# The causal mask of the numerators: zeros written by GpSimd instead of a mask product on TensorE

## The chip, the cores and the metric

One core of a Trainium2 chip. The metric is the device time of the kernel in microseconds (us), median of the runs; the profile is one execution of the same program. A measurement of this kernel tells differences of about 2% from no change.

## What is computed

Eight sequences of 1024 tokens, 256 channels, 16 heads of 16 channels, all in f32. Each goes through two attention layers and one layer of experts:

```python
# layer 0: rotated queries and keys for the numerators, plain ones for the denominators
attn_num = exp(q_rot @ k_rot.T / 4)
attn_den = sum(exp(q @ k.T / 4), axis=-1)            # over all keys, no mask
attn = where(causal == 0, 0.0, attn_num / attn_den)
y = attn @ v;  x1 = x + y @ w_out.T + b_out
# layer 1: latent keys and values, causal softmax
scores = where(causal, q @ k.T / 4, -inf);  attn = softmax(scores);  out = (attn @ v) @ Wo.T
# then a top-1 choice of 4 experts per token, each 256 -> 1024 -> 256
```

## The kernel before, in words

`build_sequences` does the attentions of all sequences, `build_experts` (not touched) the experts afterwards. Keys lie on the partitions and queries on the columns. A head's 1024 queries are two halves of 512, and each half meets its key blocks of 128: `STEPS` lists (half, key block, first query column, width), 4 steps for half 0 with widths 512, 384, 256, 128, and 8 for half 1, with 512 four times and then 512, 384, 256, 128. So 8 of 12 steps begin at the diagonal, and in these the first 128 columns of each head are the triangular block. Four heads make a group, four groups a sequence: 48 steps per attention.

Of one step there are these items. **num**: for each head a product of keys and queries into a PSUM slot (L726) and, on a diagonal step, a second matmul that adds the identity times a mask of 0 and -1e30 to the first 128 columns (L730); ACT then takes the exponential of the slot into the SBUF buffer `prob` (L830). A step up to 256 wide is one part of four heads, a wider one two parts of two heads. There are three slots (`SLOTS`), given out in the order of the items; a slot that is still being read makes PE wait. **den** (first attention only): the plain scores of 128 queries with all keys (L738), whose exponential ACT sums (L837); 128 per attention. **pv**: the product of `prob` with the values into `o_bank` (L770), issued one step after its num; it waits for ACT's exponentials. `prob` has two buffers. **ot** turns and divides the result (L783, DVE). **max** (second attention only): the row maxima of the masked scores (L752, its mask product L755, DVE's reduction L1068), which are subtracted by three more rows of the stacked operands before the group's exponentials.

Every engine runs the same list of items in order, written out by hand: `attention` gives the order of a step's own items and spreads the side work (items of the neighbouring stages, each with a step from which it is due) among them. Every engine's program goes through the list and takes what is its own; they meet by semaphores. The start (`items_of_start`) does the first attention of sequence 0 and the first projections of the next; each of seven passes of the loop (`items_of_loop`) does the first attention of one sequence, with the end of the sequence before (`finish`) and the second projections (`project_second`) beside it, then the second attention, with the next sequence's first projections beside it; `items_of_end` does the last second attention, where the residual stands ahead of the attention.

GpSimd has two kinds of items before the change: **proj**, the product of a projection with the cosine table (L868), and **residual** (step 13 of the first attention), for which it waits until the whole sequence of x (1 MB, issued by SP at L486) has landed and then adds the bias (L857); DVE's `op` at step 16 waits for that. SP issues in item order too: the router's results of the sequence before (L552, L554, item `rows` at step 12), the stacked operands of a later group (item `group`, L465, 9 or 18 DMAs; it waits for the pv of the second but last step of the last group that used the buffer), and then xs.

Of the kernel before, what the change touches and what calls it, by code (L numbers as in the profile page):

```python
# [13 lines left out]
P = 128  # L14
# [9 lines left out]
GROUP = 4  # L24
# [6 lines left out]
MASKED = -1e30  # L31
# [10 lines left out]
BF16 = mybir.dt.bfloat16  # L42
# [184 lines left out]
            + second_attention(0, []) + alone(finish(0)))  # L227


class Plan:  # L230


# [2 lines left out]
    def __init__(self, items):  # L235
        self.items = items

        def number(test):
            return {x: n for n, x in enumerate(x for x in items if test(x))}

        self.slot = number(lambda x: x[0] in self.USE_SLOT)
        self.bank = number(lambda x: x[0] in ("ot", "mx"))
        self.pv = number(lambda x: x[0] == "pv")
        self.half = number(lambda x: x[0] == "pv" and closes(x[2]))
        self.unit = number(lambda x: x[0] == "proj")
        self.swap = number(lambda x: x[0] == "swap")
        self.cosine = number(lambda x: x[0] == "cosine")
        self.job = number(lambda x: x[0] == "split" and x[4] == 1)
        self.root = number(lambda x: x[0] == "root")
        self.normed = number(lambda x: x[0] == "norm" and x[2] == 1)  # L250
        self.pick = number(lambda x: x[0] == "pick")
        self.mx = number(lambda x: x[0] == "mx")
        self.getx = number(lambda x: x[0] == "getx")
        self.residual = number(lambda x: x[0] == "residual")
        self.table = number(lambda x: x[0] == "table")
        self.rows = number(lambda x: x[0] == "rows")
        self.at = {x: n for n, x in enumerate(items)}

        self.stacked, self.maxed, count, mcount = {}, {}, [0, 0], [0, 0]
        for x in items:  # L260
            if x[0] == "group":
                count[x[2] % 2] += 18 if x[1] == 0 else 9
                self.stacked[x[1:]] = count[x[2] % 2]
            if x[0] == "maxrow":
                mcount[x[1] % 2] += 1
                self.maxed[x[1:]] = mcount[x[1] % 2]
        self.stack_total, self.max_total = count, mcount
# [23 lines left out]
def build_sequences(nc, x, wqkv, wout, bout, norms, wq, wdkv, wuk, wuv, wo, lnp, gate, gate_b,  # L291
# [5 lines left out]
    with ExitStack() as ctx:  # L297
        def sb(name, shape, dt=F32):
            return ctx.enter_context(nc.sbuf_tensor(name, shape, dt))

        def sem(name):
# [19 lines left out]
        perm_sb = sb("perm_sb", [P, 2, P])  # L321
        idf = sb("idf", [P, P])
        idb = sb("idb", [P, P], BF16)
        mask_sb = sb("mask_sb", [P, 2, P], BF16)
        table_sb = sb("table_sb", [P, 2, T])


# [33 lines left out]
        s_const = sem("s_const")  # L361
        values_padded = sem("values_padded")
        ones_written = sem("ones_written")
        slot_filled = [sem(f"slot_filled{i}") for i in range(SLOTS)]
        slot_drained = [sem(f"slot_drained{i}") for i in range(SLOTS)]
        v_step = sem("v_step")
# [18 lines left out]
        rows_out = sem("rows_out")  # L385
        in_loop = ([v_step, x_landed, residual_landed, table_landed, normed, bias_added,
                    cos_done, rot_done, split_done, onehot_ready, pv_done, o_drained, t_filled, t_drained,
                    max_split, max_out, rows_out] + slot_filled + slot_drained + parts_out + stack_in + max_in)


        consts = [(wqkv_sb, wqkv), (idf, ident_f), (idb, ident_b), (mask_sb, mask_b), (perm_sb, perm)]
# [29 lines left out]
        def run(items, b, starts=False):  # L421
# [32 lines left out]
            with nc.Block(no_gpsimd_drain=True) as block:  # L454
# [121 lines left out]
                def _(pe):  # L576
# [89 lines left out]
                    for item in items:  # L666
# [35 lines left out]
                        elif kind == "num":  # L702
# [1 line left out]
                            g, i = divmod(s, NSTEP)  # L704
                            half, kb, lo, w = STEPS[i]
                            heads = GROUP // SCORE_SLOTS[i]
                            diagonal = lo == kb * P
                            rows_ = STACK + PARTS * a
                            if i == 0 and part == 0:
                                if a == 0 and (a, g, q) in plan.stacked:  # L710
# [11 lines left out]
                            for k in range(heads):  # L722
                                j = heads * part + k
                                at = k * (2 * HALF // heads)
                                dst = slot[:, at:at + w]
                                last = nc.tensor.matmul(  # L726
                                    dst, head(turned, g % 2, 1, j, rows_)[:, kb * P:(kb + 1) * P],
                                    head(turned, g % 2, 0, j, rows_)[:, lo:lo + w], start=True, stop=not diagonal)
                                if diagonal:
                                    last = nc.tensor.matmul(dst[:, 0:P], idb[:], mask_sb[:, 0, :],  # L730
                                                            start=False, stop=True)
                            give(item, last)
                        elif kind == "den":
                            g, j, qb = item[2:5]
# [6 lines left out]
                        elif kind == "max":  # L741
                            g, j, qb = item[2:5]
                            if j == 0 and qb == 0:

                                pe.wait_ge(stack_in[g % 2], 16 * plan.stacked[(1, g, q)])
                            slot = take(item)
                            w = (qb + 1) * P
                            for k in range(2 if w <= HALF else 1):
                                lhs = head(turned, g % 2, 0, j + k, STACK)[:, qb * P:(qb + 1) * P]
                                for at in range(0, w, HALF):  # L750
                                    end = min(at + HALF, w)
                                    nc.tensor.matmul(slot[:, k * HALF + at:k * HALF + end], lhs,  # L752
                                                     head(turned, g % 2, 1, j + k, STACK)[:, at:end],
                                                     start=True, stop=end < w)
                                last = nc.tensor.matmul(slot[:, k * HALF + w - P:k * HALF + w], idb[:],  # L755
                                                        mask_sb[:, 1, :], start=False, stop=True)
                            give(item, last)
                        elif kind == "pv":
                            a, s = item[1:3]
                            g, i = divmod(s, NSTEP)  # L760
                            half, kb, lo, w = STEPS[i]

                            for k in range(SCORE_SLOTS[i]):
                                wait_drained(pe, ("num", a, s, k, q))
                            n = sum(m < plan.pv[item] for m in (plan.pv[k] for k in plan.half))
                            if kb == 0 and n >= 1:

                                pe.wait_ge(o_drained, n)
                            for j in range(GROUP):
                                last = nc.tensor.matmul(  # L770
                                    o_bank[32 * j:32 * j + HD + 1, lo - half * HALF:HALF],
                                    vs[a][:, kb, GROUP * g + j, :],
                                    prob[:, plan.pv[item] % 2, j * HALF:j * HALF + w],
                                    start=kb == 0, stop=closes(s), tile_position=(0, 32 * j))
                            last.then_inc(pv_done, 1)
                        elif kind == "ot":
                            a, g, half = item[1:4]
                            n = plan.half[("pv", a, NSTEP * g + (3 if half == 0 else NSTEP - 1), q)]
                            pe.wait_ge(o_drained, n + 1)
                            if plan.bank[item] >= 1:  # L780
                                pe.wait_ge(t_drained, plan.bank[item])
                            for i in range(4):
                                last = nc.tensor.transpose(t_bank[:, i * P:(i + 1) * P],  # L783
                                                           o_sb[:, n % 2, i * P:(i + 1) * P], idf[:])
                            last.then_inc(t_filled, 1)
                        elif kind == "mx":

                            wait_drained(pe, ("max", 1, item[2], GROUP - 1, TT - 1, q))
                            if plan.bank[item] >= 1:
                                pe.wait_ge(t_drained, plan.bank[item])  # L790
                            nc.tensor.transpose(t_bank[0:GROUP * TT, 0:P], maxes[:, :], idf[:]).then_inc(t_filled, 1)
# [60 lines left out]
                def _(pool):  # L852
                    for item in items:
# [5 lines left out]
                        elif kind == "proj":  # L859

                            n = plan.unit[item]
                            wait_drained(pool, item)
                            tables = plan.last_before(lambda k: k[0] == "table", item)
                            pool.wait_ge(table_landed, 32 * (plan.table[tables] + 1))
                            if n >= 1:

                                pool.wait_ge(rot_done, n)
                            nc.gpsimd.tensor_tensor(cosq, qs[n % 2], table_sb[:, 0, :], ALU.mult).then_inc(cos_done, 1)  # L868


                @block.vector
# [645 lines left out]
```

## Time and profile before

| | us |
|---|---|
| median of 3 runs | 4740.36 (4738.74 to 12269.93) |
| span of the profiled execution | 4740.0 |

The three runs are 4738.74, 4740.36 and 12269.93. The profile gives, for one execution, the busy time of each engine (PE matmuls, PEld weight loads, DVE VectorE, ACT ScalarE, POOL GpSimd, SP the DMA issuer), groups of instructions by kernel line, the timeline, and what ended each idle stretch of an engine. "<-" in brackets names the releaser. PEclk is the granted share of TensorE's full clock.

### The profile page before, as it was taken

The page shows a single profiled execution, that of the slowest core. Times are in us where ns is not written, and L with a number is a line of the kernel's source. Part 1 is how long each engine was busy: PE and PEld are TensorE (multiplying, and loading weights), DVE is VectorE, ACT ScalarE, POOL GpSimd, SP SyncE. Part 2 cuts the span into 40 slices and gives each one's busy share as a digit, 9 for nine tenths or more (in the row PEclk, how much of TensorE's full clock was granted, in tenths as well). Part 3 has the DMA queues.
Part 4 walks back from the last instruction along what each step waited for, and adds up shares of the span by engine and source line. Part 5 has one row for each costly group of instructions (what it writes and reads, how often), then busy time and mean ns, then how long its engine had stood idle before and what let it go on. Part 6 is the DMA issues. An engine that isn't in the chain of part 4 may idle for free. (4 is left out here: it accounts for less than half of the span.)

```text
span 4740.0 us, 58354 instructions
## 1 busy us (share of the span) xinstructions
PE 3735.1 (79%) x21740; PEld 1782.1 (38%) x21741; DVE 2234.8 (47%) x3777; ACT 2394.6 (51%) x3653; POOL 407.4 (9%) x290
## 2 busy tenths in 40 slices
PE   4878887888788778877887788778877576198889
PEld 2223333433343333333333343334333333176556
DVE  4433565356535643564356435643565554022222
ACT  1868743874487448744874487448733032011111
POOL 1000000000000000000000000000000100522222
PEclk8989998999899989998999899989998788599999
DMA  5434224322532253224322531343133221211111
GB/s 126 94 81 84 60 53 107 79 59 54 116 76 52 63 113 70 52 59 110 75 54 63 109 79 46 68 108 81 47 70 78 55 42 50 85 44 46 39 42 39
DMA packets 195793, 335.04 MB, mean 71 GB/s; under 512 B 30926, under 2 KB 67919, under 8 KB 194272
## 3 DMA queue, kind: packets, MB, share of 16 engines
q1 hardware_dynamic: 184768, 305.12, 29.0%
q0 software_dynamic: 10752, 26.26, 1.8%
q8 instruction: 174, 2.85, 0.3%
q14 instruction: 99, 0.81, 0.1%
HBM read 221.27 MB, written 110.58 MB: 70 GB/s over the span
## 5 line engine op out<-in xcount | busy, mean ns | idle before, releaser
L830 ACT ACTIVATE prob<-slot 128x1024 f32<-128x1024 f32 (+2 forms) x1280 | 1183.5, 938 | 1376.6 <-PE slot L730 894.8
L837 ACT ACTIVATE slot<-slot 128x1024 f32<-128x1024 f32 x1024 | 1044.9, 1021 | 80.2 <-PE slot L738 80.2
L726 PE MATMUL slot<-turned 99*128 99x512 bf16 (+6 forms) x3072 | 803.5, 337 | 296.0 <-issue 89.3
L1068 DVE TENSOR_REDUCE maxes<-slot 128x1 f32<-128x768 f32 (+7 forms) x768 | 704.0, 954 | 316.9 <-PE slot L755 313.7
L738 PE MATMUL slot<-plain 96*128 96x512 bf16 x2048 | 626.6, 398 | 123.9 <-ACT slot L837 67.3
L770 PE MATMUL o_bank<-prob,vs 128*17 128x512 f32 (+3 forms) x6144 | 678.5, 516 | 19.0 <-ACT o_sb L848 8.7
L752 PE MATMUL slot<-turned 96*128 96x512 bf16 (+3 forms) x1536 | 425.7, 357 | 218.7 <-DMA turned<-head_parts 137.3
L726 PEld LDWEIGHTS slot<-turned 96*128 96x128 bf16 (+1 forms) x3072 | 280.8, 100 | 745.1 <-issue 262.9
L730 PE MATMUL slot<-mask_sb,idb 128*128 128x128 bf16 x2048 | 402.6, 225 | 0.0
L868 POOL TENSOR_TENSOR tmp<-tmp,table_sb 128x1024 f32<-128x1024 f32 x68 | 166.4, 2447 | 2647.3 <-ACT tmp L813 1638.3
L752 PEld LDWEIGHTS slot<-turned 96*128 96x128 bf16 x1536 | 133.0, 105 | 509.3 <-DVE maxes L1068 164.3
L738 PEld LDWEIGHTS slot<-plain 96*128 96x128 bf16 x2048 | 152.2, 100 | 448.2 <-ACT slot L837 182.4
L1404 ACT ACTIVATE hst<-ht_ps 128x1024 f32<-128x1024 f32 x68 | 69.6, 1024 | 443.2 <-PE ht_ps L1356 443.2
L1346 PE MATMUL h_ps<-w_sb,xgt 128*128 x544 | 253.4, 610 | 0.0
L1365 PE MATMUL y_ps<-w_sb,hst 128*128 x1088 | 246.2, 379 | 4.8 <-ACT hst L1404 4.8
L1417 DVE TENSOR_TENSOR hs<-h_ps,b_sb 128x1024 f32<-128x1024 f32 x68 | 83.3, 1224 | 344.9 <-PE h_ps L1346 344.9
L755 PE MATMUL slot<-mask_sb,idb 128*128 128x128 bf16 x1024 | 241.6, 244 | 0.0
L968 DVE CAST parts<-tmp 128x1024 bf16<-128x1024 f32 x104 | 105.2, 1011 | 275.8 <-ACT tmp L813 161.7
L1365 PEld LDWEIGHTS y_ps<-w_sb,hst 128*128 128x128 f32 x1088 | 206.4, 190 | 60.8 <-issue 36.2
L730 PEld LDWEIGHTS slot<-mask_sb,idb 128*128 128x128 bf16 x2048 | 206.5, 101 | 25.6 <-issue 17.5
L770 PEld LDWEIGHTS o_bank<-prob,vs 128*17 128x17 f32 x6144 | 104.4, 96 | 268.6 <-issue 220.4
L837 ACT ACTIVATION_READ_ACCUMULATOR slot<-slot 128x1 f32 x1024 | 198.1, 193 | 0.0
(143 smaller groups left out, 3575.0 us busy)
## 6 DMA issues: line engine op xcount, KB each, us to landing
head_parts<-parts SPq DMA_DIRECT2D x312, 256.0 KB
turned<-head_parts SPq DMA_DIRECT2D x455, 128.0 KB, 7.7
plain<-head_parts SPq DMA_DIRECT2D x231, 128.0 KB, 6.9
turned<-head_parts SPq DMA_DIRECT2D x65, 384.0 KB, 5.9
turned<-head_parts SPq DMA_DIRECT2D x65, 256.0 KB, 5.7
plain<-head_parts SPq DMA_DIRECT2D x33, 384.0 KB, 4.7
xs<-in_x SPq DMA_DIRECT2D x10, 1024.0 KB, 17.5
rows<-xn SPq DMA_DIRECT2D x9, 1024.0 KB, 4.3
```

Of the source, the lines that this page charges most:

```text
L726: last = nc.tensor.matmul(dst, head(turned, g % 2, 1, j, rows_)[:, kb * P:(kb + 1) * P], head(turned, g % 2, 0, j, rows_)[:, lo:lo + w], s ...
L730: last = nc.tensor.matmul(dst[:, 0:P], idb[:], mask_sb[:, 0, :], start=False, stop=True)
L738: last = nc.tensor.matmul(slot[:, cols], head(plain, g % 2, 0, j, STACK)[:, qb * P:(qb + 1) * P], head(plain, g % 2, 1, j, STACK)[:, cols] ...
L752: nc.tensor.matmul(slot[:, k * HALF + at:k * HALF + end], lhs, head(turned, g % 2, 1, j + k, STACK)[:, at:end], start=True, stop=end < w)
L755: last = nc.tensor.matmul(slot[:, k * HALF + w - P:k * HALF + w], idb[:], mask_sb[:, 1, :], start=False, stop=True)
L770: last = nc.tensor.matmul(o_bank[32 * j:32 * j + HD + 1, lo - half * HALF:HALF], vs[a][:, kb, GROUP * g + j, :], prob[:, plan.pv[item] % 2 ...
L830: nc.scalar.activation(dst.rearrange("p (h n) -> p h n", h=heads)[:, :, 0:w], slot[:].rearrange("p (h n) -> p h n", h=heads)[:, :, 0:w], A ...
L837: nc.scalar.activation(slot[:], slot[:], ACT.Exp, scale=SCALE, accum_out=sums[:, qb, h:h + 1]).then_inc(drained(item), 1)
L868: nc.gpsimd.tensor_tensor(cosq, qs[n % 2], table_sb[:, 0, :], ALU.mult).then_inc(cos_done, 1)
L1068: nc.vector.reduce_max(maxes[:].rearrange("p (j t) -> p j t", t=TT)[:, j:j + heads, qb], slot[:].rearrange("p (h n) -> p h n", h=heads)[:, ...
L1346: last = nc.tensor.matmul(h_ps[:, half * HALF:(half + 1) * HALF], xgt[:, k % 2, c * P:(c + 1) * P], w.rearrange("p e n -> p (e n)"), start ...
L1365: last = nc.tensor.matmul(y_ps[k % 2][:, 0:D], hst[:, k % 2, c, :], w.rearrange("p e n -> p (e n)"), start=c == 0, stop=c == HC - 1)
```

## The change

On diagonal steps the mask product and its use of `mask_sb` go. GpSimd instead takes, after the last part's exponential of a diagonal step, the first 128 columns of the four heads in `prob` and keeps an element where query >= key (`affine_select`: value = -partition + column >= 0), else writes 0.0, in place. pv waits for that (`masked`) besides the exponentials. The mask product of the maxima (L755) stays, with a mask tensor of its own half only.

```diff
+def diagonal(s):
+    half, kb, lo, w = STEPS[s % NSTEP]
+    return lo == kb * P
...
+        self.masked = number(lambda x: x[0] == "num" and diagonal(x[2]) and x[3] == SCORE_SLOTS[x[2] % NSTEP] - 1)
...
-        mask_sb = sb("mask_sb", [P, 2, P], BF16)
+        mask_sb = sb("mask_sb", [P, P], BF16)
...
                                 last = nc.tensor.matmul(
                                     dst, head(turned, g % 2, 1, j, rows_)[:, kb * P:(kb + 1) * P],
-                                    head(turned, g % 2, 0, j, rows_)[:, lo:lo + w], start=True, stop=not diagonal)
-                                if diagonal:
-                                    last = nc.tensor.matmul(dst[:, 0:P], idb[:], mask_sb[:, 0, :],
-                                                            start=False, stop=True)
+                                    head(turned, g % 2, 0, j, rows_)[:, lo:lo + w], start=True, stop=True)
...
                             for k in range(SCORE_SLOTS[i]):
                                 wait_drained(pe, ("num", a, s, k, q))
+                            if diagonal(s):
+                                pe.wait_ge(masked, plan.masked[("num", a, s, SCORE_SLOTS[i] - 1, q)] + 1)
...
+                        elif item in plan.masked:
+
+                            a, s = item[1:3]
+                            for k in range(SCORE_SLOTS[s % NSTEP]):
+                                wait_drained(pool, ("num", a, s, k, q))
+                            n = plan.pv[("pv", a, s, q)]
+                            block_ = prob[:, n % 2, :].rearrange("p (h n) -> p h n", h=GROUP)[:, :, 0:P]
+                            nc.gpsimd.affine_select(block_, block_, [[0, GROUP], [1, P]], ALU.is_ge, 0.0, base=0,
+                                                    channel_multiplier=-1).then_inc(masked, 1)
```

## Rows read from the trace of the kernel before

**Rows 1.** The page, busy us of each engine (share of the span), instructions
```profile
PE 3735.1 (79%) x21740; PEld 1782.1 (38%) x21741; DVE 2234.8 (47%) x3777; ACT 2394.6 (51%) x3653; POOL 407.4 (9%) x290
```
**Rows 2.** Sums by stretch: from:to length, busy of each engine, PEclk, DMA share, GB/s
```profile
820.90:1075.70 254.80, 227.00 (x1325) 97.36 (x1325) 116.67 (x240) 202.42 (x335) 13.91 (x5) 0.95 0.34 72
1075.70:1275.70 200.00, 159.63 (x1075) 70.87 (x1075) 131.75 (x181) 84.06 (x97) 9.93 (x4) 0.92 0.34 79
```
**Rows 3.** Groups by line, whole span: count, busy us, mean ns, idle before and releaser
```profile
L730 PE MATMUL slot<-mask_sb,idb 128*128 128x128 bf16 x2048 | 402.6, 225 | 0.0
...
L868 POOL TENSOR_TENSOR tmp<-tmp,table_sb 128x1024 f32<-128x1024 f32 x68 | 166.4, 2447 | 2647.3 <-ACT tmp L813 1638.3 <-DVE tmp L1007 1009.1
...
L857 POOL TENSOR_TENSOR xs<-xs,bout_sb 128x2048 f32<-128x2048 f32 x8 | 36.1, 4514 | 929.2 <-DMA xs<-in_x 929.2
L418 POOL MEMSET turned<- 3x4096 bf16 x2 | 7.0, 3506 | 0.3 <-POOLq L1508 0.3
```
**Rows 4.** Timeline of PE, four heads of a diagonal step 128 wide: start, us
```profile
964.55 0.22 PE L726 MATMUL slot<-turned 96*128 96x128 bf16 x1
964.61 0.22 PE L730 MATMUL slot<-mask_sb,idb 128*128 128x128 bf16 x1
964.67 0.22 PE L726 MATMUL slot<-turned 96*128 96x128 bf16 x1
```
**Rows 5.** Waits from 820 to 1080: total us, times, longest
```profile
ACT prob L830 <- PE slot L730: 37.8, 17, 17.6
ACT prob L830 <- PE slot L726: 23.4, 16, 3.6
```
**Rows 6.** Timeline around the residual of one pass, by engine
```profile
893.72 0.41 SPq L486 DMA_DIRECT2D xs<-in_x  x1
...
898.04 1.01 ACT L830 ACTIVATE prob<-slot 128x1024 f32<-128x1024 f32 x1
...
903.75 0.62 PE L770 MATMUL o_bank<-prob,vs 128*17 128x256 f32 x8
...
910.99 4.51 POOL L857 TENSOR_TENSOR xs<-xs,bout_sb 128x2048 f32<-128x2048 f32 x1 [120.81 <-DMA xs<-in_x]
```
**Rows 7.** Timelines of PE and POOL, first and last pass: pv(14) and L857
```profile
429.69 0.63 PE L770 MATMUL o_bank<-prob,vs 128*17 128x256 f32 x8
...
437.64 4.52 POOL L857 TENSOR_TENSOR xs<-xs,bout_sb 128x2048 f32<-128x2048 f32 x1 [134.26 <-DMA xs<-in_x]
...
3260.16 0.63 PE L770 MATMUL o_bank<-prob,vs 128*17 128x256 f32 x8
...
3267.73 4.53 POOL L857 TENSOR_TENSOR xs<-xs,bout_sb 128x2048 f32<-128x2048 f32 x1 [118.95 <-DMA xs<-in_x]
```
**Rows 8.** The gap between two passes: PE's wait, and the sums 806.4 to 826.9
```profile
PE slot L726 <- issue: 15.6, 1, 15.6
...
806.40:826.90 20.50, 5.96 (x22) 3.45 (x22) 2.78 (x4) 3.27 (x6) 0.00 (x0) 0.50 0.55 125
```
**Rows 9.** Timelines of the second attention, steps 8 to 14: ACT, PE and SP
```profile
1116.90 1.02 ACT L830 ACTIVATE prob<-slot 128x1024 f32<-128x1024 f32 x1
...
1118.35 1.05 PE L770 MATMUL o_bank<-prob,vs 128*17 128x512 f32 x8
...
1120.28 1.02 ACT L830 ACTIVATE prob<-slot 128x1024 f32<-128x1024 f32 x1 [0.70 <-PE slot L730]
...
1121.45 0.63 PE L770 MATMUL o_bank<-prob,vs 128*17 128x256 f32 x8
...
1122.14 2.22 SPq L465 DMA_DIRECT2D turned<-head_parts  x5
...
1133.32 0.29 PE L752 MATMUL slot<-turned 96*128 96x128 bf16 x1 [4.72 <-DMA turned<-head_parts]
```
**Rows 10.** Timelines of POOL and DVE, a cosine product beside a subtraction
```profile
787.32 2.86 POOL L868 TENSOR_TENSOR tmp<-tmp,table_sb 128x1024 f32<-128x1024 f32 x1 [21.28 <-ACT tmp L813]
...
788.00 3.26 DVE L969 TENSOR_TENSOR rest<-tmp,parts 128x1024 f32<-128x1024 f32 x1
```

More of the change, by code:

```diff
@@ L363, in build_sequences @@
         ones_written = sem("ones_written")
+        masked = sem("masked")
         slot_filled = [sem(f"slot_filled{i}") for i in range(SLOTS)]
@@ L387, in build_sequences @@
                     cos_done, rot_done, split_done, onehot_ready, pv_done, o_drained, t_filled, t_drained,
-                    max_split, max_out, rows_out] + slot_filled + slot_drained + parts_out + stack_in + max_in)
+                    max_split, max_out, rows_out, masked] + slot_filled + slot_drained + parts_out + stack_in + max_in)
         consts = [(wqkv_sb, wqkv), (idf, ident_f), (idb, ident_b), (mask_sb, mask_b), (perm_sb, perm)]
@@ L706, in _ @@
                             heads = GROUP // SCORE_SLOTS[i]
-                            diagonal = lo == kb * P
                             rows_ = STACK + PARTS * a
@@ L755, in _ @@
                                 last = nc.tensor.matmul(slot[:, k * HALF + w - P:k * HALF + w], idb[:],
-                                                        mask_sb[:, 1, :], start=False, stop=True)
+                                                        mask_sb[:], start=False, stop=True)
                             give(item, last)
@@ L1479 @@
     at = np.arange(P)
-    keys_first = np.where(at[:, None] > at[None, :], MASKED, 0.0)
-    mask = np.stack([keys_first, keys_first.T], 1)
+    mask = np.where(at[:, None] < at[None, :], MASKED, 0.0)
     before = np.stack([at[:, None] < at[None, :], np.ones((P, P), bool)], 1).astype(f32)
```

## The prediction

> **What bounds the kernel now.** I read the engines' busy shares first. TensorE (PE) is busy for 79% of the span, ScalarE (ACT) 51%, VectorE (DVE) 47%, GpSimd (POOL) 9% [rows 1]. No engine is full, so an average says little; the stages have to be read one by one. The sums by stretch, for one sequence, show two stages of different kinds [rows 2]. In the first attention (820.9 to 1075.7) PE is busy 227 of 255 us and ACT 202: two engines feed each other through three PSUM slots. In the second (1075.7 to 1275.7) PE has 160 of 200 us, ACT 84, DVE 132: there the chains of waits count. Seven loop passes hold one attention of each kind each; the start holds one more of the first, the end one more of the second, so eight of each.
>
> The groups by line then give what is removed and what the new work resembles [rows 3]: 2048 mask products at L730, and GpSimd's two elementwise lines, L868 (proj) and L857 (residual). GpSimd spends most of the span waiting, 929.2 us of it on the DMA that brings xs. Until now nobody stands behind that wait; the change puts the masks there.
>
> **What is removed.** The mean of 225 ns at L730 [rows 3] is latency, not price. The timeline shows matmuls start to start: 964.55, 964.61, 964.67 [rows 4], so a mask product holds the queue for 0.06 us, and its weight load lies beside it. 2048 x 0.06 = 123 us of PE. A part of the scores with two heads is filled 0.12 us earlier, one with four heads 0.24 us.
>
> Of this only what ends a wait of ACT, or shortens a chain, counts. In the first attention ACT waited for L730 17 times, 37.8 us, of which 17.6 is the one at the start of the pass; so 20.2 us in 16 waits [rows 5]. Each gets 0.12 to 0.24 shorter: 16 x 0.18 = 2.9 us; some of the 16 waits for L726 have masks earlier in the same PE run, for which I add 0.2 (an estimate). Elsewhere ACT has filled slots before it and the saving becomes idle time of PE. So 3.1 us per first attention, x8 = 25 us gained (bounds 10 and 8 x 7.7 = 61, where all of 128 x 0.06 would count).
>
> **What is added on GpSimd.** 512 affine_selects (8 masked steps x 4 groups x 16 attentions), each of 128x512 f32, one input, in place. No row of before shows this operation. Below: the memset L418 writes 4096 columns in 3506 ns, 0.86 ns each, so 0.44 us. Above: L868 to L857 is (4514 - 2447) / 1024 = 2.02 ns per column with two inputs, 0.38 us fixed, so 1.41 us [rows 3]. I take 1.0 us, between them, as it reads one input and not two, and 0.1 us for the two semaphores: 1.1 us from the end of the exponential to the release of the value product (pv, L770). The extra wait on PE I cost at nothing: 0 to 0.05 us x 512 = 25 us at most. The Trainium skill, "GPSIMD Engine Reference", section 3.1, has a one-input loop of 512 elements at 769 ns; with it the wait would be 0.9 us and every sum below some 10 us lower.
>
> **The residual's place in GpSimd's queue.** GpSimd works in program order. The item residual is at step 13; there it waits for the whole DMA of xs, then adds for 4.5 us. The mask of step 14 now stands behind it, pv of step 14 waits for that mask, and behind that pv stands all of PE, then ACT for lack of filled slots. In the pass shown, SP issues the DMA at 893.72, L857 runs from 910.99 to 915.50, and pv(14) began at 903.75, its exponentials having ended at 899.05 [rows 6]. Afterwards pv(14) starts at 915.50 + 1.1 = 916.6, 12.9 us late. The issue hangs on the router's result for the sequence before and SP's 18 stack loads, which the change hardly moves. The other passes: L857's end minus pv(14) is 12.5 us in the first and 12.1 in the last [rows 7]; over the seven it is 87.5 in all (11.0 to 15.0), plus 7 x 1.1 = 95 us. The end stage has its residual ahead of its attention, so seven, not eight.
>
> What hides it? ACT holds two filled slots, so it goes on for 2 us, but it lacks them afterwards: at the next place where PE is the slow one (the wout product) the delay is 0.3 us less than at pv(14). DVE's wait for bias_added (7 us here) vanishes, but PE did not wait for it. Against this, PE's clock: after the idle stretch at the end of a pass it was at the lower level, 0.50 of full (1.2 GHz), to 826.9, 6 us after work began again [rows 8]; it will be so after this stall, in a stretch where ACT mostly sets the pace: 0.5 us each. Together 95 - 2 + 3 = 96 us.
>
> **The masks in a closed chain.** In the first attention denominators stand between exponential and pv (4.7 us apart at step 14 [rows 6]); half 1 has fewer of them, but ACT then has filled slots to work on. I cost the waits there at nothing; without that cover two of them per group would cost 0.6 us each, 32 x 1.2 = 38 us. In the second attention nothing stands between. Exponentials of step 8 end at 1117.92, pv(8) starts at 1118.35; exponentials of step 10 end at 1121.30, pv(10) starts at 1121.45; on it hangs SP's load at 1122.14, and on that PE's wait of 4.72 us until 1133.32 [rows 9]. With masks on GpSimd: exponentials of step 8 end 0.1 earlier, 1117.82 + 1.1 = 1118.92 for pv(8), 0.57 late; num(10) behind it is 0.24 shorter, so its exponential is 0.33 late and ends at 1121.63; pv(10) at 1122.73, 1.3 us late. The DMA, and with it the next group's maxima, are as late. Of the four ends of groups, the last lies beside the tail that ends a pass (PE waits 15.6 us there [rows 8]) and the second hangs partly on DVE's splits: 1.3 + 0.6 + 1.3 = 3.2 us per second attention. Savings outside this chain (step 3 and some of steps 0 to 2, the rest lying in the DMA's shadow): 5 x 0.24 = 1.2. Net 2.0 x 8 = 16 us lost; with 0.44 us per mask about 0 (both delays shrink by the same 0.56), with 1.41 some 36.
>
> **GpSimd and VectorE together.** Where L868 ran from 787.32, DVE's subtraction at 788.00 took 3.26 us, and L868 itself 2.86, not 2.35 [rows 10]. So two such operations don't run side by side. A mask can wait for up to 1.2 us of DVE work, and DVE's splits for up to 1.0 us of mask, mostly off the path; 1 us per sequence, 8 us (bounds 0 and 40). The Trainium skill, "SBUF — State Buffer", section "SBUF: two separate sides", says that the pair of ports is an exclusive lock for a whole instruction, and the trace agrees.
>
> **Sum.** 4740.0 - 25 + 96 + 16 + 8 = 4835 us. The profiled span of 4740.0 stands 0.4 under the median of 4740.4, so nothing is added.
>
> **Rivals.**
> 1. TensorE is the bound, and all its savings count. For it: 79% busy, PE waits on ACT mostly 0.4 us at a time. Then -123 of mask products stand against the stall of 96 alone, if masks come in under 0.5 us: 4740 - 123 + 96 = 4713, faster, though by under 2%. Against it: ACT's waits for L730 are only 20 us per first attention [rows 5]. It decides where over 96 of 123 us are on the path. Chance 0.10.
> 2. The residual's wait does no harm, since the time is made up further on (the order of items hides it): 4740 - 25 + 16 + 8 = 4739. Against it: PE has nothing before pv(14) in its queue, and later waits hang on PE itself. Chance 0.06.
> 3. The masks cost 2 us and more, as each meets DVE's work or the operation is slower than an addition. Then pv(8) and pv(10) are each 1 us later still: 3 x 2 x 8 = 48, plus 7 at the residual and 16 in the first attention: 4906, slower. For it: [rows 10], and no row of this operation. Chance 0.19.
> The forecast's own case: 0.65, with 4790 to 4875.
>
> **From this the numbers.** Likeliest 4835. Within 2% is about what a measurement of this kernel can tell from no change, that is 4645 to 4835: the likeliest case lies on that border, half of it (0.33) on each side; slower by over 2% is 0.33 + 0.18 = 0.51, same 0.45, faster by over 2% 0.04 (rival 1 without the stall: 4740 - 123 = 4617). The range takes in part of rivals 2 and 3: 4755 to 4900.
>
> **What the profile will show.** L730 gone, L726 unchanged in number. 512 GpSimd operations of 0.9 to 1.2 us. In each of seven passes PE idle for about 12 us before the pv of step 14, released by GpSimd, right after L857. Waits of PE for GpSimd in the second attention of 0.5 to 1.2 us at steps 8 to 10. ACT's busy time as before. Wrong would be: no such stall (the DMA lands early), masks over 1.5 us, or a pass no longer than the 472 us of now ((3267.73 - 437.64) / 6 [rows 7]).

## The result, and the profile after

| kernel | median us | ratio to the kernel before (95% interval) |
|---|---|---|
| before | 4739.99 | |
| changed | 4866.10 (4852.46 to 4869.67) | 1.0274 (1.0249 to 1.0299) |
| forecast | 4835, range 4755 to 4900 | 1.020 |

The run of 12269.93 us of the kernel before is left out of the ratio. The change makes the kernel 126 us slower by the medians (130 by the ratio) where 95 were forecast; that lies inside the range. The profiled execution has a span of 4862.8 us. Its page, busy time of each engine:

```profile
PE 3677.8 (76%) x19692; PEld 1669.5 (34%) x19693; DVE 2280.8 (47%) x3777; ACT 2393.4 (49%) x3653; POOL 792.4 (16%) x802
```

Against [rows 1]: 2048 matmuls less, ScalarE's busy time as before, GpSimd's nearly doubled (512 instructions more). The groups by line, which answer to [rows 3]:

```profile
L881 POOL TENSOR_SCALAR_AFFINE_SELECT prob<-prob 128x512 f32<-128x512 f32 x512 | 379.7, 743 | 2849.2 <-ACT prob L835 2810.0 <-DVE tmp L1008 38.4
...
L862 POOL TENSOR_TENSOR xs<-xs,bout_sb 128x2048 f32<-128x2048 f32 x8 | 36.0, 4494 | 168.2 <-DMA xs<-in_x 168.2
```

A mask takes 0.74 us in the mean, less than the 1.0 I took. GpSimd now waits only 168.2 us for xs, not 929.2: it comes to that wait later, from the masks, and everything behind it now counts. The timeline of the pass that [rows 6] show of before, by engine (SP, POOL, PE):

```profile
906.48 0.41 SPq L493 DMA_DIRECT2D xs<-in_x  x1
...
906.99 0.64 POOL L881 TENSOR_SCALAR_AFFINE_SELECT prob<-prob 128x512 f32<-128x512 f32 x1 [4.87 <-ACT prob L835]
924.31 4.50 POOL L862 TENSOR_TENSOR xs<-xs,bout_sb 128x2048 f32<-128x2048 f32 x1 [16.69 <-DMA xs<-in_x]
928.76 1.23 POOL L881 TENSOR_SCALAR_AFFINE_SELECT prob<-prob 128x512 f32<-128x512 f32 x2
...
929.54 1.06 PE L775 MATMUL o_bank<-prob,vs 128*17 128x256 f32 x8 [14.94 <-POOL prob L881]
```

This is the forecast stall: the mask of step 13 at 906.99, then 16.69 us of waiting for the DMA, the bias addition, and right after it the two masks that had queued up (steps 14 and 15, 1.23 us together). TensorE starts the value product of step 14 at 929.54 after 14.94 us of idling. The first and the last pass, as in [rows 7]:

```profile
442.74 1.06 PE L775 MATMUL o_bank<-prob,vs 128*17 128x256 f32 x8 [13.40 <-POOL prob L881]
...
3370.66 1.06 PE L775 MATMUL o_bank<-prob,vs 128*17 128x256 f32 x8 [12.99 <-POOL prob L881]
```

The sums by stretch show what the stall does to the clock (the last three numbers are the granted clock, the DMA share and GB/s):

```profile
914.60:929.50 14.90, 0.00 (x1) 0.00 (x0) 0.00 (x0) 1.88 (x4) 5.19 (x3) 0.52 0.66 123
929.50:936.00 6.50, 6.46 (x28) 1.88 (x29) 0.69 (x1) 4.39 (x8) 0.49 (x1) 0.50 0.01 3
```

TensorE is granted the lower level, 0.50 of full (1.2 GHz), through most of its idle time and for 6.5 us of work behind it; the pv above takes 1.06 us, the same one 0.62 before [rows 6]. By attention (starts of PE's work taken as borders), before and after:

```profile
820.94:1079.84 258.90, 229.83 (x1346) 99.04 (x1348) 118.04 (x243) 204.88 (x339) 13.91 (x5) 0.96 0.35 73
1079.84:1290.15 210.31, 157.45 (x1059) 69.62 (x1060) 131.24 (x180) 82.19 (x94) 9.93 (x4) 0.90 0.33 79
```

```profile
831.65:1108.50 276.85, 226.74 (x1210) 92.07 (x1211) 120.78 (x243) 206.14 (x340) 36.96 (x38) 0.91 0.33 68
1108.50:1321.55 213.05, 153.44 (x939) 62.75 (x940) 134.88 (x180) 80.88 (x93) 35.91 (x35) 0.90 0.33 77
```

In this pass the first attention is 18.0 us longer and the second, with the gap up to the next pass, 2.7. The chain of [rows 9], steps 8 to 14 of the second attention, in the changed kernel:

```profile
1146.10 0.64 POOL L881 TENSOR_SCALAR_AFFINE_SELECT prob<-prob 128x512 f32<-128x512 f32 x1 [24.48 <-ACT prob L835]
1146.88 1.05 PE L775 MATMUL o_bank<-prob,vs 128*17 128x512 f32 x8 [0.77 <-POOL prob L881]
...
1149.66 1.31 POOL L881 TENSOR_SCALAR_AFFINE_SELECT prob<-prob 128x512 f32<-128x512 f32 x2 [1.51 <-ACT prob L835]
1150.45 0.63 PE L775 MATMUL o_bank<-prob,vs 128*17 128x256 f32 x8 [0.87 <-POOL prob L881]
...
1161.99 0.29 PE L755 MATMUL slot<-turned 96*128 96x128 bf16 x1 [4.37 <-DMA turned<-head_parts]
```

From pv(8) to pv(10) it takes 3.57 us, 3.10 before (1118.35 to 1121.45), and both wait for GpSimd, 0.77 and 0.87 us. A mask alone takes 0.64; with 0.07 to 0.13 before and 0.14 behind it there is 0.8 to 0.9 us between exponential and pv.

### The profile page after: what moved, and what is told of

Same layout as the page of the kernel before. It is cut to its first block and busy times, and to the rows that moved or that the text cites. A ratio compares the mean times of both kernels' runs of the same rounds, so it can differ in the third digit from the quotient of the medians.

```text
span 4862.8 us, 55347 instructions
## 1 busy us (share of the span) xinstructions
PE 3677.8 (76%) x19692; PEld 1669.5 (34%) x19693; DVE 2280.8 (47%) x3777; ACT 2393.4 (49%) x3653; POOL 792.4 (16%) x802
## 5 line engine op out<-in xcount | busy, mean ns | idle before, releaser
L732 PE MATMUL slot<-turned 99*128 99x512 bf16 (+6 forms) x3072 | 732.2, 344 | 250.4 <-issue 74.0
L775 PE MATMUL o_bank<-prob,vs 128*17 128x512 f32 (+3 forms) x6144 | 692.9, 526 | 225.1 <-POOL prob L881 215.8
L881 POOL TENSOR_SCALAR_AFFINE_SELECT prob<-prob 128x512 f32<-128x512 f32 x512 | 379.7, 743 | 2849.2 <-ACT prob L835 2810.0
L741 PE MATMUL slot<-plain 96*128 96x512 bf16 x2048 | 642.1, 407 | 150.7 <-ACT slot L842 81.6
L755 PE MATMUL slot<-turned 96*128 96x512 bf16 (+3 forms) x1536 | 434.7, 363 | 206.3 <-DMA turned<-head_parts 121.2
L732 PEld LDWEIGHTS slot<-turned 96*128 96x128 bf16 (+1 forms) x3072 | 244.7, 101 | 687.1 <-issue 266.7
L755 PEld LDWEIGHTS slot<-turned 96*128 96x128 bf16 x1536 | 134.8, 106 | 507.6 <-DVE maxes L1082 171.8
L758 PE MATMUL slot<-mask_sb,idb 128*128 128x128 bf16 x1024 | 245.2, 247 | 0.0
L982 DVE CAST parts<-tmp 128x1024 bf16<-128x1024 f32 x104 | 85.8, 825 | 254.5 <-ACT tmp L818 164.4
L983 DVE TENSOR_TENSOR rest<-tmp,parts 128x1024 f32<-128x1024 f32 x104 | 182.6, 1756 | 3.6
```

The lines of the kernel that those rows point to most:

```text
L732: last = nc.tensor.matmul(dst, head(turned, g % 2, 1, j, rows_)[:, kb * P:(kb + 1) * P], head(turned, g % 2, 0, j, rows_)[:, lo:lo + w], s ...
L741: last = nc.tensor.matmul(slot[:, cols], head(plain, g % 2, 0, j, STACK)[:, qb * P:(qb + 1) * P], head(plain, g % 2, 1, j, STACK)[:, cols] ...
L775: last = nc.tensor.matmul(o_bank[32 * j:32 * j + HD + 1, lo - half * HALF:HALF], vs[a][:, kb, GROUP * g + j, :], prob[:, plan.pv[item] % 2 ...
L881: nc.gpsimd.affine_select(block_, block_, [[0, GROUP], [1, P]], ALU.is_ge, 0.0, base=0, channel_multiplier=-1).then_inc(masked, 1)
L983: link(nc.vector.tensor_tensor(rest[:], src, parts[:, par, 0, :], ALU.subtract))
```

## The experiments

Ratios are to the kernel before, timed on the same chip; medians of before were 4737, 4725 and 4729 us in the three sessions, so ratios are compared, not medians. Where a pass is cited, it is of the profiled execution.

| run | ratio (95%) | mean clock |
|---|---|---|
| changed kernel | 1.0274 (1.0249 to 1.0299) | 0.891 |
| e1_add_at_op | 1.0110 (1.0074 to 1.0145) | 0.905 |
| e2_no_mask | 0.9991 (0.9978 to 1.0005) | 0.899 |
| e3_before_plus_wait | 1.0154 (1.0125 to 1.0182) | 0.903 |
| e4_both_masks | 1.0105 (1.0078 to 1.0132) | 0.914 |
| e5_products_at_den | 0.9958 (0.9942 to 0.9975) | 0.909 |
| e6_first_attention_only | 1.0042 (1.0025 to 1.0059) | 0.911 |
| e8_mask_by_part | 1.0078 (1.0054 to 1.0101) | 0.900 |
| e9_mask_twice | 1.0259 (1.0238 to 1.0280) | 0.891 |
| f1_before_plus_products | 1.0009 (1.0001 to 1.0018) | 0.920 |
| f4_before_three_times | 1.0175 (1.0153 to 1.0196) | 0.922 |
| f3_by_part_plus_products | 1.0093 (1.0079 to 1.0107) | 0.907 |
| f2_best_of_change | 1.0049 (1.0034 to 1.0063) | 0.917 |

### The stall: e1 and e3

e1 moves the wait and the addition on GpSimd by three steps; there the masks of steps 14 and 15 are done and the next is that of step 20:

```diff
-                        if kind == "residual":
-                            pool.wait_ge(residual_landed, 16 * (plan.residual[item] + 1))
+                        if kind == "op" and item[1:3] == (0, 0):
+                            pool.wait_ge(residual_landed, 16 * (plan.residual[("residual", q)] + 1))
```

> The changed kernel, with GpSimd's wait for xs and its bias addition moved from item residual (step 13) to item op (step 16), behind the mask of step 15 and ahead of the next one, that of step 20. Theory (the masks of steps 14 and 15 stand behind a DMA wait in GpSimd's queue; 13.8 us in each of 7 passes): 7 x 13.8 = 97 us go, and 4765 to 4775 remain; the mask of step 14 runs 0.1 us after its exponentials and pv(14) waits for nothing on GpSimd. Rival (the price is that of 512 short waits for masks and of the shared port, and the stall was made up elsewhere): 4830 or more.

e3 does the opposite, the wait alone, in the kernel before:

```diff
                             for k in range(SCORE_SLOTS[i]):
                                 wait_drained(pe, ("num", a, s, k, q))
+                            if a == 0 and s == 14 and ("residual", q - 1) in plan.residual:
+                                pe.wait_ge(bias_added, plan.residual[("residual", q - 1)] + 1)
```

> The kernel before, mask products kept and no work on GpSimd added, but PE waits before pv of step 14 for GpSimd's bias addition, as the change made it do by way of the queue. Theory: the wait alone costs L857's end minus pv(14), 12.5 us a pass, 87 in all, not made up: 4740 + 87 = 4827 (4815 to 4840). Rival (made up further on in the pass): below 4775.

e1 is at +1.10%, a little above the 4775 us that were expected at most (its four times run from 4770 to 4799), so 1.64% or 78 us went. Between the two profiled spans, 4862.8 and 4768.7, it is 94 us, but e1's profiled execution is the fastest of its four. PE's waits, total us, times, longest, first of the changed kernel, then of e1, then of e3:

```profile
PE o_bank L775 <- POOL prob L881: 215.8, 136, 14.9
```

```profile
PE o_bank L775 <- POOL prob L881: 119.6, 131, 2.4
```

```profile
PE o_bank L772 <- POOL xs L859: 89.5, 7, 14.8
```

The seven stalls of the changed kernel, read one by one, are 13.0 to 14.9 us long and 96.1 in all; what is left of its 215.8 us is what e1 has (119.6), so every other wait for a mask stays as it was. In e1 the mask of step 14 and its pv stand in the timeline like this:

```profile
896.82 0.64 POOL L881 TENSOR_SCALAR_AFFINE_SELECT prob<-prob 128x512 f32<-128x512 f32 x1 [2.27 <-ACT prob L835]
...
901.46 0.63 PE L775 MATMUL o_bank<-prob,vs 128*17 128x256 f32 x8
```

4.0 us of cover are left. e3 shows that the wait alone is enough: +1.54%, 73 us, for 89.5 us of waiting, a little under the 75 to 100 expected; so about a fifth of such a stall is made up. The rivals by which all of the stall is made up or the short waits carry it all are out: the stall makes 73 to 94 of the 126 us.

Most of that fifth can be read in the traces, and I had overlooked it. DVE's `op` (step 16) waits for the bias addition, and at the scores issued behind pv(16) PE waits for DVE, once in a pass. Before, then e1:

```profile
PE slot L726 <- DVE xs L1036: 9.1, 5, 4.1
```

```profile
PE slot L732 <- DVE xs L1050: 17.1, 7, 4.8
```

The changed kernel and e3 have no such wait: TensorE has already stood still for the same bias addition at pv(14). In place of the 96.1 us of stall e1 so has 17.1 at this later point, and the difference of 79.0 is close to the 78 that moving it gave; for e3 it is 89.5 less 9.1, or 80.4, against 73.

### What the removed products were worth: e2 and e4

e2 leaves the numerators without any mask (the product removed, and GpSimd's item and PE's wait for it too):

```diff
-                            if diagonal(s):
-                                pe.wait_ge(masked, plan.masked[("num", a, s, SCORE_SLOTS[i] - 1, q)] + 1)
...
-                        elif item in plan.masked:
...
```

> The changed kernel without any causal mask of the numerators: neither products on TensorE nor zeros from GpSimd (this part of the computation is left out). It shows what taking the 2048 products away is worth by itself. As the prediction sized it: 25 us in the first attentions and some 1.2 x 8 plus 0.5 x 8 in the second, so 4700. Rival A, TensorE is the bound: 4740 - 123 = 4617. Rival B, the products lay in idle time anyway: 4735 to 4740.

e4 is e1 with the product kept beside GpSimd's zeros:

```diff
-                                    head(turned, g % 2, 0, j, rows_)[:, lo:lo + w], start=True, stop=True)
+                                    head(turned, g % 2, 0, j, rows_)[:, lo:lo + w], start=True,
+                                    stop=not diagonal(s))
+                                if diagonal(s):
+                                    last = nc.tensor.matmul(dst[:, 0:P], idb[:], mask_sb[:, 0, :],
+                                                            start=False, stop=True)
```

> e1_add_at_op with the mask products on TensorE kept as well, so that every diagonal block is masked twice (the second time zeros over zeros). Against e1 it gives the worth of the removed products where masks on GpSimd are waited for, against before the price of these waits alone. If the products are worth 40 us: 4810. If they are worth nothing in that setting: 4770, as e1. If the waits alone cost nothing: 4740.

e2 comes out at 0.9991: 2048 products, 123 us of TensorE's queue, are worth 4 us (interval -10 to +2), where I had counted some 38. e4 agrees, less sharply: with the products 1.0105, without them 1.0110, and the two intervals leave 21 us either way. So the waits for masks cost 1.2% or 56 us (e1 over e2; the intervals leave 38 to 74) in the ratio, 34 in the spans (4768.7 and 4735.1, e1's fastest execution). The forecast's two terms for chain and ports are 24, but some 14 us of saving in the second attentions are already taken off in them, so 38 is what to compare.

The mean clock gives a hint to where the saving went. The view by cores, of e2 and of the kernel before:

```profile
core 0: 4735.1 us, clock 0.899
```

```profile
core 0: 4740.0 us, clock 0.912
```

With two levels, 0.5 and 1, the time at the lower one is (1 - clock) x 2 x span: 956 us in e2, 834 before, 122 more; all ten runs of e2 lie at 0.899 to 0.904 and all 13 of before beside them at 0.910 to 0.915. e4 (0.914) and e1 (0.905) differ in the same sense.

The wait behind pv(16) is a second place where the saving went. In e2, where GpSimd's order is that of before, it is

```profile
PE slot L732 <- DVE xs L1039: 20.4, 7, 4.1
```

that is 11.3 us more than before (9.1), in all seven passes and not in five. A TensorE with less to do comes to that wait earlier, and the wait ends with the DMA of xs and the bias addition, which did not come earlier: from the first pv of a pass to the end of the addition it is 83.6 to 86.3 us in the seven passes of the kernel before and 85.4 to 87.7 in e2.

### Is it the clock? e5, f1, f4, f3

e5 puts 2048 products of the same shape back into e2 where TensorE mostly idles, ahead of the denominators; f1 does it to the kernel before, f4 three times as many, f3 to e8 (below):

```diff
                             for half in range(2):
                                 cols = slice(half * HALF, (half + 1) * HALF)
+                                nc.tensor.matmul(slot[:, half * HALF:half * HALF + P], idb[:], mask_sb[:],
+                                                 start=True, stop=True)
```

> e2_no_mask (no causal mask of the numerators; that part of the computation is left out) with 2048 products of the same shape put back, two ahead of each denominator's scores in the first attention, where the real product overwrites them. Question: why was taking 2048 products away worth only 4 us? Theory: in the first attention they lay in TensorE's idle time, and without them its clock stands at the lower level longer (761 us of the attentions in e2, 652 in the kernel before); then the products cost nothing here, 4720 to 4740, and the time at the lower clock falls below 700 us. Rival: TensorE's work is on the path, and 2048 x 0.06 = 123 us more of it show at least by half: 4790 or more.

> The kernel before, mask products kept, with two products of identity and mask put ahead of each denominator's scores in the first attention (2048 more in all, overwritten by the real ones, results unchanged). Clock theory (products in TensorE's idle time hold its clock at the upper level; e5 gained 0.3% over e2 by them): less time at the lower clock than the 652 us of the kernel before, and 4700 to 4730, faster than both kernels of the study. Rival 1 (the clock was already at its best here, as the mask products do that work): 4737 to 4750. Rival 2 (more work on the path): 4760 or more.

> f1 with three times as many products (six ahead of each denominator's scores, 6144 in all, 0.36 us for each denominator). If the clock is what they buy, the time at the lower clock falls no further in the first attention and the work begins to show: slower than f1 by 10 to 60 us. If idle time there were unlimited: as f1. If every product were on the path: f1 + 246 us.

> e8_mask_by_part (all numerators masked by GpSimd, part by part, bias addition at op) with the 2048 products ahead of the denominators. If the lower clock took back what the change freed, this gains what e5 gained over e2, 0.3% or 16 us: 4740 to 4750 against a kernel before of 4737. If not: 4765 or more.

e5 was faster than e2 with more work: 0.9958 against 0.9991, intervals apart (its median of 4707 us is under the 4720 to 4740 expected), and its clock is higher (view by cores, e5, then f1, then f4):

```profile
core 0: 4714.1 us, clock 0.909
```

```profile
core 0: 4729.0 us, clock 0.920
```

```profile
core 0: 4815.7 us, clock 0.922
```

By that alone the clock would seem the whole answer, though the wait behind pv(16) also falls, from 20.4 in e2 to 4.1 us in e5, by as much as e5 gained. But f1, from which I expected a kernel faster than both, missed: the time at the lower clock falls from 834 to 757 us of the whole span (the 652 and 761 of the expectations count the attentions alone), and the kernel is as long as before (1.0009). f3 gained nothing either (1.0093 against 1.0078 for e8, intervals overlapping). f4's clock hardly rises further, and 4096 products more cost 1.66%, 79 us of their 246, over the 10 to 60 expected. So such products do raise the clock, at each of three kernels that got 2048 of them, and taking the mask products away lowers it. The net price of 2048 products ahead of the denominators is small (4 us in f1, -16 in e5), but that isn't to say that they lie beside the path. In f4, where the clock stands still, a third of the added work shows. For 2048 that would be 39 us (an estimate from f4 against f1), and f1's 77 us less at the lower level can give back 38 at most, as half speed becomes full. Both accounts, on the path and paid back by the clock or never on the path, give f1's time. How much of the 38 us that I had expected the clock took, how much the wait behind pv(16), and how much was never on the path, these runs don't settle.

### The waits for the masks: e6, e8, e9 and f2

e6 leaves the second attention to TensorE (`x[1] == 0 and` in `masked`, the wait for a == 0 alone, the product kept for a == 1):

> e1_add_at_op with GpSimd's zeros in the first attentions only; the second ones keep the mask product on TensorE. Theory (the price of the masks is paid in the second attention's chain from exponential to pv, where nothing stands between): the second attentions are as in the kernel before, and 4735 to 4755 remain. Rival (the price comes from GpSimd's share of the port, or falls on both attentions alike): 4760 or more.

e8 masks part by part:

```diff
-                            for k in range(SCORE_SLOTS[s % NSTEP]):
-                                wait_drained(pool, ("num", a, s, k, q))
+                            wait_drained(pool, item)
+                            heads = GROUP // SCORE_SLOTS[s % NSTEP]
...
-                            nc.gpsimd.affine_select(block_, block_, [[0, GROUP], [1, P]], ALU.is_ge, 0.0, base=0,
+                            nc.gpsimd.affine_select(block_, block_, [[0, heads], [1, P]], ALU.is_ge, 0.0, base=0,
```

> e1_add_at_op with one affine_select for each part of a step: steps of two parts get two calls of 128x256, the first beside ACT's second part. Theory: the wait behind the last exponential falls from 0.74 to about 0.4 us at steps 8 and 9 (not at step 10, which has one part), so 0.3 us for each of 32 groups of the second attention at most: 4770 to 4780. Rival (the number of GpSimd's instructions counts, 768 and not 512): slower than e1, 4790 or more.

e9 does each select twice, the second behind a wait for the first:

```diff
+                            for k in range(2):
+                                nc.gpsimd.affine_select(block_, block_, [[0, GROUP], [1, P]], ALU.is_ge, 0.0, base=0,
+                                                        channel_multiplier=-1)
+                                if k == 0:
+                                    pool.wait_ge(masked, 2 * plan.masked[item] + 1)
```

> e1_add_at_op with each affine_select done twice, one after the other, so that each mask takes 0.70 us longer. By the prediction's chain (pv(8) and pv(10) of some three groups per second attention, and the cover of the first attention holding): 2 x 0.7 x 3 x 8 = 34 us at most, 4800 to 4815. Rival A, every one of 512 masks is exposed: 4780 + 358 = 5140. Rival B, masks are off the path altogether: 4780.

f2 joins e6, masks by part and the products ahead of the denominators:

> GpSimd's zeros in the first attentions only and part by part, mask products on TensorE in the second ones, bias addition at op, and the 2048 products ahead of the denominators. From e6 (+0.42%), less 0.1 for masks by part and 0.3 for the products: 4730 to 4745, the same as the kernel before. If masks on GpSimd gave anything in the first attention, it would be faster than f1_before_plus_products; theory: it isn't.

e6 is at +0.42%, 20 us, in the middle of what was expected. So of e1's 1.10% the second attentions carry 0.68%, 32 us (the intervals leave 14 to 50). But the first attention isn't free: e6 has products removed and masks that I had costed at nothing, and is still 20 us slower than before (12 to 28). PE's wait for GpSimd in it:

```profile
PE o_bank L779 <- POOL prob L885: 15.7, 33, 1.2
```

All 33 lie at steps 8 and 9 of a group, at the end of half 1, where the cover was taken for granted. The wait behind pv(16) is 19.3 us in e6, 10.2 more than before. Counted pv by pv, the 119.6 us of e1 are 15.8 in the first attentions and 103.8 in the second: there 19.4 at step 8 and 35.6 at step 10, the two of the forecast, but also 33.8 at step 0, the first of a group, which it had not counted.

e8 has shorter waits for masks, 87.9 us in all against 119.6; in their place pv waits more for ScalarE (17.6 us against 0.9). The time is 1.0078 against 1.0110; the intervals overlap, so a gain isn't shown, but 256 more GpSimd instructions did not make it slower.

e9 missed: 1.0259, 1.49% or 71 us over e1, twice the 34 at most. PE's wait for GpSimd in e9:

```profile
PE o_bank L775 <- POOL prob L882: 199.6, 132, 3.2
```

80.0 us more than in e1, at nearly the same number of places (132, 131), and 71 of them come out in the time. Of the 80.0 the second attentions have 60.4, where the expectation had at most 34, and the first 19.6, where it had none. So once the wait is there, more of it shows almost whole; 0.7 us more at 512 masks would be 358 us, and four fifths stay covered. e9's clock, 0.891 against 0.905, goes the same way: 2 x (0.109 x 4849.0 - 0.095 x 4768.7) = 151 us more at the lower level.

f2, at 1.0049 (4753 us, over the 4730 to 4745 expected), is no better than e6. No version with GpSimd's masks beats the kernel before, and neither does any other of these runs that computes the whole of it.

### The shared port

The timelines of the changed kernel, POOL and DVE, show the case of [rows 10] with a mask in it:

```profile
1053.49 1.48 POOL L881 TENSOR_SCALAR_AFFINE_SELECT prob<-prob 128x512 f32<-128x512 f32 x1 [3.64 <-ACT prob L835]
```

```profile
1053.26 1.22 DVE L983 TENSOR_TENSOR rest<-tmp,parts 128x1024 f32<-128x1024 f32 x1
1054.52 1.01 DVE L985 CAST parts<-rest 128x1024 bf16<-128x1024 f32 x1
```

The mask comes during DVE's subtraction and ends only 0.50 us after it: it takes 1.48 us and not 0.64, and the cast that follows takes 1.01 and not 0.69, its median. In the whole trace 91 of the 512 masks took over 0.7 us, all of them beside work of DVE; they make the mean 0.74 where the median is 0.64. The Trainium skill, "SBUF — State Buffer", section "SBUF: two separate sides", calls this an exclusive lock on a pair of ports for a whole instruction, and the durations agree. DVE's busy time rose by 46 us in all (2234.8 to 2280.8); its price on the path was not measured by itself.

## Why the prediction was right, and where it was not

- **The residual's place in GpSimd's queue, 96 us.** Right in mechanism and place; PE's stalls come to 96.1 us, and the time to 78 us by ratios (94 by spans). What was wrong is "but PE did not wait for it", of DVE's wait for the bias addition. It holds for the pass shown, but in five of seven passes PE waited, 9.1 us in all, and in e1 17.1; that much of the stall stood there anyway. What is made up, put at 2 us, is 18 by the ratios. That 95, the forecast idling, meets 96.1 so closely is partly luck: a mask with its semaphores took 0.8 and not 1.1 us, 2 us too much over seven passes, and the bias addition ended later against pv(14), 3 us too little.
- **pv(14) late by 12.9 us in the pass shown.** It idled 14.94. The DMA of xs was issued 12.76 us later than before (906.48 against 893.72), behind the router's result, and the idling began only 10.85 later than pv(14) had (914.60 against 903.75). In the first and last pass it was 13.4 and 13.0.
- **A mask at 1.0 us.** It was 0.64 alone, 0.74 in the mean. This term was too high.
- **"So 3.1 us per first attention, x8 = 25 us gained."** This step failed. All products together, in both attentions, are worth 4 us (e2), where this term and the 14 us inside the chain's make 38. I took the waits of ACT for L730 as if each would shorten by what the product takes, overlooked the wait behind pv(16), which takes 11.3 us more in e2, and took the clock as given; e2 has 122 us more at the lower clock. The shares of these three stay open.
- **"I cost the waits there at nothing" in the first attention.** This failed too: e6 is 20 us slower than the kernel before with the masks in the first attention only, and 15.7 us of PE's waits for them are in its trace, at steps 8 and 9. The rest of the 20 isn't split further. The 38 us named for the case without that cover were nearer than nothing, but too high.
- **The closed chain, 16 us.** It exists as drawn: pv(8) and pv(10) wait for GpSimd 0.77 and 0.87 us. By e1 less e6, the second attentions cost 32 us (14 to 50), with a mask of 0.74 and not 1.0 us. The chain left out the waits at step 0 of a group (33.8 of 103.8 us in e1), and e9's 60.4 us in the second attentions, against 34 at most, show its slope too low by almost half.
- **Sum.** With the savings of the second attentions (9.6 and 4) taken out of the chain's term, the forecast is 96 for the stall, 37.6 for short waits and ports, less 38.6 of savings, so 95. By the ratios it was 78 (e1), 56 (e1 over e2) and 4 (e2), so 130. The saving was too high by 34 us, the short waits too low by 18 (38 is the lower end of their interval), and the stall too high by 18, which hid a part of the other two. The time lies in the range because the largest term was right in place and near in size.
- **Rivals.** That TensorE is the bound, with all its savings counting, is refuted by e2; that the whole stall is made up is refuted by e3 and e1. Of the third, masks of 2 us and more, nothing came: the longest took 1.67 us.

## What to carry to other kernels

Work given to an engine that idles stands behind everything the engine already waits for, in program order: look for its DMA waits first, and read when each one ends against when the new work is due. Here one line of order was worth 1.6%, more than everything else in the change. Before counting a product's removal, look at who waits for it, and at the next wait that the faster engine will only reach sooner. Where a new engine comes into a chain, its latency counts wherever nothing else stands in between, however idle it is: 0.7 us more for each of 512 masks showed as 80 us of waits and 71 of time.

## What the runs showed of the hardware that had not been expected

- A GpSimd affine_select of 128x512 f32, in place: 0.64 us alone, 0.13 us after ScalarE's end of two-part steps, pv of TensorE 0.14 us after its end.
- TensorE with less work got less clock, in the profiled executions: 0.899 without the 2048 mask products, 0.912 with them, 0.920 with 2048 more ahead of the denominators, and 0.922 with 6144 more. In e5 more work even gave less time (0.9958 against 0.9991).
